# Two operations moved ahead in their engines' queues: ScalarE's copy of turned probabilities, GpSimd's bias addition to residual rows

## What was changed

In ScalarE's program the copy of the turned probabilities (batch k-4) moves from behind the exponentials (batch k-1) to ahead of them, in every slot. In GpSimd's program the addition of the bias `bo` to the residual rows of the band before, once a band in slot 0, moves from behind the product of probabilities and inverted sums of slot 0, and the power of the second normalisation, to ahead of that product. The operations, their operands and their waits are the same.

```diff
@@ ScalarE, body(j)
                 for k in range(BATS):
+                    b, kb = lag(j, k, 4)
+                    if b.inside:
+                        for count in due(probabilities_turned, b.lin(BATS, kb + 1)):
+                            act.wait_ge(probabilities_turned, count)
+                        for count in due(values_weighted, b.lin(BATS, kb - 1)):
+                            act.wait_ge(values_weighted, count)
+                        n = UNITS[kb // G]
+                        act.copy(pT[0:KK, kb % 2, 0:n, :], ps_t[kb % 2][0:KK, 0:n, :]).then_inc(turned_probabilities_kept, 1)
                     b, kb = lag(j, k, 1)
                     if b.inside:
                         for count in due(maxima_made, b.lin(BATS, kb + 1)):
...
                         mm.then_inc(exponentials_made, 1)
-                    b, kb = lag(j, k, 4)
-                    if b.inside:
-                        for count in due(probabilities_turned, b.lin(BATS, kb + 1)):
-                            act.wait_ge(probabilities_turned, count)
-                        for count in due(values_weighted, b.lin(BATS, kb - 1)):
-                            act.wait_ge(values_weighted, count)
-                        n = UNITS[kb // G]
-                        act.copy(pT[0:KK, kb % 2, 0:n, :], ps_t[kb % 2][0:KK, 0:n, :]).then_inc(turned_probabilities_kept, 1)
@@ GpSimd, body(j)
                 for k in range(BATS):
+                    b = j.at(-1)
+                    if k == 0 and b.inside:
+                        for count in due(residual_loaded[b.parity], b.turn(16, 16), pool):
+                            pool.wait_ge(residual_loaded[b.parity], count)
+                        pool.tensor_tensor(x_res[0:HT, b.parity], x_res[0:HT, b.parity],
+                                           bo_sb[0:HT].broadcast_to([HT, 2, C]), ALU.add).then_inc(residual_biased, 1)
                     b, kb = lag(j, k, 1)
                     if b.inside:
                         for count in due(sums_inverted, b.lin(BATS, kb + 1), pool):
...
                         pool.tensor_tensor(rs2[0:HT, :], ve2[0:HT, :], half_sb[0:HT, :], ALU.pow).then_inc(ln2_scale, 1)
-                    b = j.at(-1)
-                    if k == 0 and b.inside:
-                        for count in due(residual_loaded[b.parity], b.turn(16, 16), pool):
-                            pool.wait_ge(residual_loaded[b.parity], count)
-                        pool.tensor_tensor(x_res[0:HT, b.parity], x_res[0:HT, b.parity],
-                                           bo_sb[0:HT].broadcast_to([HT, 2, C]), ALU.add).then_inc(residual_biased, 1)
```

## The program it belongs to

```python
# attention: q, k, v are projections of the layer-normalised x
logits = jnp.einsum('ndhw,ndkhw->nkhw', q, k_unf) * scale     # k_unf: the 49 neighbours
attn = jax.nn.softmax(logits, axis=1)
out = jnp.einsum('nkhw,ndkhw->ndhw', attn, v_unf)
...
x = x + (out @ wo.T + bo)
# experts, on t = x as tokens, xf the layer-normalised t
probs = jax.nn.softmax(xf @ gate_w + gate_b, axis=-1)
top2_vals, top2_idx = jax.lax.top_k(probs, 2)
h = jax.nn.gelu(xf @ w1 + bb1, approximate=False)             # for each expert
acc = acc + we[:, None] * (h @ w2 + bb2)                      # we: 0 unless in the top two
...
t = t + acc
```

## Where the time went without the edit

| | |
|---|---|
| median of 3 runs | 1895.94 us (1894.98 to 1896.83) |
| profiled execution | 1891.8 us, span 1890.0 us, mean granted TensorE clock 0.97 |
| busy over the span | TensorE 92%, VectorE 62%, ScalarE 49%, GpSimd 62% |
| 60 to 1060 us (attention), busy us of 1000 | TensorE 957.13, VectorE 740.42, ScalarE 548.87, GpSimd 714.10; granted clock 1.00 |
| 1095 to 1890 us (experts), busy us of 795 | TensorE 738.25, VectorE 388.80, ScalarE 358.04, GpSimd 420.95; granted clock 0.96 |

### Its profile

The page is one execution under the profiler, slowest core; times in us unless marked ns, Lnnn a source line. Parts: engine busy times, 40 slices in busy tenths (PEclk is TensorE's granted clock), DMA queues, the critical chain, the costliest instruction groups (busy, mean ns, idle before and its releaser), DMA issues.

```text
span 1890.0 us, 75938 instructions
## 1 busy us (share of the span) xinstructions
PE 1744.0 (92%) x27232; PEld 1524.6 (81%) x27233; DVE 1169.5 (62%) x4030; ACT 932.2 (49%) x3389; POOL 1165.9 (62%) x1166
## 2 busy tenths in 40 slices
PE   3799999999999999999999973999999999999996
PEld 3588787878887878787878762999999999999996
DVE  3377777787777777777777754444445545544453
ACT  1455555555555555555555532444444444444443
POOL 1367777767777777777767754555455555555554
PEclk8799999999999999999999965999999999999998
DMA  2543344444334333434343325777777777777774
GB/s 80 139 138 112 104 111 114 113 107 109 108 106 122 106 110 105 111 103 125 103 113 101 101 69 185 157 158 159 160 163 160 165 160 159 160 158 160 161 166 70
DMA packets 205559, 241.71 MB, mean 128 GB/s; under 512 B 25553, under 2 KB 170177, under 8 KB 205016
## 3 DMA queue, kind: packets, MB, share of 16 engines
q1 hardware_dynamic: 164008, 182.86, 34.3%
q0 software_dynamic: 41280, 55.11, 18.2%
HBM read 155.19 MB, written 85.19 MB: 127 GB/s over the span
## 4 chain that ended last, share of the span: by engine, by line
PE 41%; DMA 23%; issue 14%; DVE 12%; ACT 3%; POOL 3%; SPq 2%; POOLq 1%; DVEq 0%; ACTq 0%
DMA out<-f_y,f_id 21%; PE ps_s L629 8%; PE ps_o L657 6%; PE ps_vy L731 5%; PE ps_vy L691 5%; PE ps_qk L586 4%; PE ps_t L640 4%; PE ps_qk L593 3%; DVE w L955 3%; PE ps_vy L715 3%; ACT s_sb L1111 2%; POOL out L1308 2%; DVE st L832 2%; DVE x_sb L867 2%; PE ps_s L616 2%
## 5 line engine op out<-in xcount | busy, mean ns | idle before, releaser
L1308 POOL DMA_INDIRECT out<-f_y,f_id x212 | 341.6, 1611 | 337.8 <-DMA out<-f_y,f_id 240.2
L1111 ACT ACTIVATE s_sb<-ps_s,mx 128x120 f32<-128x120 f32 x784 | 276.9, 363 | 302.5 <-DVE mx L985 302.3
L758 PE MATMUL pf_h<-f_xT,f_w 128*128 128x256 f32 x1696 | 386.2, 381 | 3.2 <-DMA f_w<-in_W 2.0
L1236 POOL TENSOR_TENSOR s_sb<-s_sb,rs 128x360 f32<-128x360 f32 x336 | 220.5, 657 | 256.1 <-DVE rs L997 252.0
L758 PEld LDWEIGHTS pf_h<-f_xT,f_w 128*128 128x128 f32 x1696 | 315.9, 191 | 43.0 <-DMA f_w<-in_W 2.4
L1069 DVE CAST f_hh<-f_h 128x512 fp32r<-128x512 f32 x212 | 107.7, 508 | 308.7 <-ACT f_h L1198 308.7
L1198 ACT ACTIVATE f_h<-pf_h,b_sb 128x256 f32<-128x256 f32 x424 | 177.7, 470 | 184.7 <-PE pf_h L758 103.2
L1275 POOL DMA_INDIRECT slots<-xn,pos x224 | 221.5, 989 | 58.2 <-issue 53.4
L629 PE MATMUL ps_s<-k_pad,q_bd 128*64 128x70 f32 (+2 forms) x5152 | 247.5, 237 | 0.0
L785 PE MATMUL pf_y<-w_hi,f_hh 128*128 x848 | 244.3, 288 | 0.1
L985 DVE TENSOR_REDUCE mx<-ps_s 128x3 f32<-128x360 f32 x336 | 149.8, 446 | 148.8 <-PE ps_s L629 148.8
(11 more groups left out here) (134 smaller groups left out, 3680.5 us busy)
## 6 DMA issues: line engine op xcount, KB each, us to landing
f_w<-in_W SPq DMA_DIRECT2D x106, 512.0 KB, 4.1
f_x<-slots SPq DMA_DIRECT2D x106, 272.0 KB, 2.8
v_win<-v_pad SPq DMA_DIRECT2D x488, 40.0 KB
v_win<-v_pad SPq DMA_DIRECT2D x244, 60.0 KB
x_in<-in_x SPq DMA_DIRECT2D x56, 224.0 KB, 3.5
v_pad<-v_sb SPq DMA_DIRECT2D x224, 56.0 KB
x_res<-in_x SPq DMA_DIRECT2D x56, 224.0 KB, 2.8
out<-x_sb SPq DMA_DIRECT2D x56, 224.0 KB, 3.2
```

What stands on the lines that cost most here:

```text
L758: mm = pe.matmul(pf_h[2 * n.parity + half][:, k, :], f_w1[:, n.slot(4), c, P * hc:P * hc + P], f_xT[:, n.parity, c, :], start=(c == 0), st ...
L1111: mm = act.activation(s_sb[:, kb, t, :], ps_s[kb % 2][:, t], ACT.Exp, bias=mx[:, kb, t:t + 1], accum_out=sm[:, kb, t:t + 1])
L1236: pool.tensor_tensor(s_sb[:, kb, 0:n, :], s_sb[:, kb, 0:n, :], rs[:, kb, 0:n].unsqueeze(2).broadcast_to([P, n, KK]), ALU.mult).then_inc(pr ...
L1308: pool.indirect_dma_start(out, bass.IndirectOffsetOnAxis(ap=f_id[:, i.slot(4), h, :], axis=0), f_y[:, i.parity, h, :], None, compute_op=AL ...
```

## On the chip

Change in run time: -1.7%.

The kernel with both moves takes 1862.97 us (median of 4 runs, 1858.37 to 1864.16), beside 1895.46 us for the kernel before on the same chip. The ratio is 0.9826, 95% interval 0.9807 to 0.9844: 1.7% faster, some 32 us. The forecast was 1867 us, between 1854 and 1885.

What follows compares the result with a forecast made beforehand. TensorE was taken to bound the attention stage: 1896 - 35 (wait for turned probabilities) + 7 (later exponentials) = 1868 us, put at 1867 as a little of the low-part wait may vanish; 8 times in 10 between 1854 and 1885.

Steps and rivals of the forecast that it cites:

- The total and the sign: Whole kernel: 1867 us, down from 1896; chance 0.90 of being faster by over 0.2%.
- The copy's place frees TensorE, and GpSimd's move only makes it safe: Attention: ScalarE's copy ahead of the exponentials ends TensorE's wait for turned probabilities, 0.62 us a band, minus 35 us in all.
- VectorE's shorter product: Attention: moving GpSimd's addition gives VectorE about 1 us back each band at its 112x4 product, overlapping the copy's gain.
- What is given back comes by the later exponentials, 6 to 8 us: Band's second batch inversion: exponentials start up to 0.38 us later behind the copy, costing 0.1 to 0.15 us a band.
- The strongest rival, a slower kernel at 1917 us: Attention: exponentials behind the waiting copy add 0.38 us to each band and no wait shrinks, 1896 + 21; slower: chance 0.05.

## Looking back

### Why the time was right and its main step was not

**The total and the sign: right.** The forecast of 1867 us (1854 to 1885) stands beside 1862.97 us measured. TensorE did bound attention, its wait for the turned probabilities did go from 12.4 us in 20 bands (400 to 780 us) to nothing, and the expert stage did not change. In part that was luck: the kernel makes both moves, so the wait was gone whichever of them frees TensorE. The same reasoning gives 1863 to 1872 us for the copy alone, which took 1882.76 us.

**"The copy's place frees TensorE, and GpSimd's move only makes it safe": wrong.** This is the step that failed. The forecast gave ScalarE's copy all 35 us of that wait and counted VectorE's shorter product at nothing, as an overlap. With the copy's move alone the kernel took 1882.76 us, 12.6 us less than before; with GpSimd's addition moved alone it took 1861.44 us, 34 us less (ratio 0.9817, 0.9802 to 0.9832) and no different from both together (0.9826, 0.9807 to 0.9844). On top of the addition's move the copy's adds nothing that these runs resolve.

**The cause: GpSimd's addition held up VectorE.** The addition (1.27 us) had just started when VectorE came to a product of 112x4 elements with both inputs in SBUF, and that product took 1.20 us in place of 0.15. One microsecond of VectorE's time a band was lost there (49 us of busy time over the span), just ahead of the maxima of the next batch. On those maxima hang the exponentials and ScalarE's copy behind them. Behind them in VectorE's own queue stand the inverted sums, and on these hangs GpSimd's queue, whose power at the end of the band lets VectorE normalise a later band's rows for TensorE. TensorE's wait for turned probabilities was only the first visible end of this. Moved ahead of the first product, the addition falls beside VectorE instructions of which one input is in PSUM, and these are not held: beside it the low part of the normalised rows took 0.62 us (0.61 without it) and the residual sum 0.68 (0.68).

The Trainium skill, "SBUF — State Buffer", section "Who interferes with whom", says that a VectorE instruction with two SBUF inputs contends with a GpSimd instruction that reads SBUF, that the port pair which they share is an exclusive lock, and that VectorE with at most one SBUF input is free of this outside its two-port modes. The trace agrees in both directions: 1.20 us beside the addition and 0.15 without it for two SBUF inputs, no change for an input from PSUM. With the addition cut in two the product took 0.65 us and the product behind it 0.64 in place of 0.15, one hold for each half, and the kernel took 1892.01 us, 0.2% less than before.

**"What is given back comes by the later exponentials, 6 to 8 us": somewhat too small, and in the wrong place.** TensorE's wait for the heads' low part, which this term was to lengthen, stayed at 2.6 us in the window of 400 to 780 us. What was given back is a new wait: 3.7 us in that window, 0.18 us a band, 10 us over 56 bands, before TensorE turns the first normalisation's rows. It stands at the end of GpSimd's queue. That queue came only 0.4 us a band earlier, not 1.0: VectorE, let go sooner, then waited 0.7 us a band for the ranks that TensorE makes, just ahead of the inverted sums (14.1 us in 20 bands, no such row before). With both moves and GpSimd's power for the first normalisation put ahead of the product before it, TensorE's new wait vanished and the kernel took 1849.56 us, 13 us less. The same queue is the best account of why the copy alone gave so little. In the kernel before it already reached TensorE just in time: in one band the rows were normalised at 622.49 us and TensorE began to turn them at 622.54, and its weight load waited 1.4 us for them in the whole window. With the copy alone TensorE waited 6.9 us there in that window; with the copy and the power moved and the addition left in its old place, that wait was gone and the kernel took 1865.03 us.

**The sum, checked by the band.** In the trace VectorE's product returns every 18.97 us before (929.4 us for 49 bands), every 18.45 us after (867.3 for 47). That is 0.52 us a band, or 29 us for 56 bands, the difference of the two profiled spans (1890.0 and 1860.8 us). Of it, 0.45 us is TensorE's idle time, which fell from 0.84 to 0.39 us a band (41.1 of these 929.4 us, 18.2 of these 867.3): the lost wait of 0.62 less the new one. The remaining 0.06 us is TensorE's busy time, 18.13 to 18.06 us a band for the same matmuls; their ends are modelled in the profile, so whether that is work or waiting stays open. With the copy alone the band took 18.78 us (882.6 for 47), so 11 us in all by the same reckoning, against 12.6 us measured.

**The strongest rival, a slower kernel at 1917 us: did not happen.** With both moves the exponentials that follow a copy started up to 0.4 us later after their maxima, but TensorE turns their results only two slots after, and its wait for the heads' low part did not grow. The time fell.

### What to carry to other kernels

When an instruction of a few elements takes a microsecond, look at what GpSimd does beside it, and weigh what stands behind that instruction in every queue, not only the first wait that it ends in. Removing a wait is worth only as much as the second-longest chain into the same engine allows: here two chains met TensorE within the same tenths of a microsecond, a change that shortened one gave 12.6 us, and one that shortened both gave 34. Two changes that free the same wait can each look like the cause; run each alone before either is credited.

### What the runs showed of the hardware

In these runs the hold lasted as long as the GpSimd instruction beside it, and fell on the next candidate too. Beside an addition of 1.27 us one VectorE instruction of 0.15 us took 1.20; the same addition in two halves, 1.42 us together, made two of them take 0.65 and 0.64 us, and gained 2.6 us of the kernel's 1895. A pass over 112x256 elements within SBUF looks held in the same manner in both kernels: of the two that follow each other, the one beside GpSimd's spreading of the queries (1.67 us) took 1.77 us, the other 0.40, as the kernel after shows:

```profile
598.75 1.67 POOL L1258 TENSOR_TENSOR q_bd<-q_sb,own_sb 128x896 f32<-128x896 f32 x1
...
598.80 1.77 DVE L846 TENSOR_SCALAR xn<-x_sb,mv,rs 112x256 f32<-112x256 f32 x1
...
600.57 0.40 DVE L846 TENSOR_SCALAR xn<-x_sb,mv,rs 112x256 f32<-112x256 f32 x1
```

No run moved the two apart, so that this is the same hold, and what it costs, is not shown.
